# A state-space layer with a routed FFN: packed halves in the sorted table, and half-width tiles for the rest of each expert

## The diff under test

There are three parts. First, the rows go into the sorted table as packed pairs: `high_r` and `r_low_rows` split each batch once, and every 32-bit word of a table row holds an fp16 high and an fp16 low half. The tile's turn then yields both halves, interleaved, and the matmuls read them in place with a step of two elements; `rows_high` and `rows_low` of the tiles fall away. The buffers for loaded rows go from 4 to 2, those for turned rows from 3 to 4. Second, the last full tiles are listed in a pass of their own (53 to 56), and the rest, tiles 57 to 77, has 128 rows each: 57 full and 21 half tiles. Only these wait for the padding rows. Third, the sections of the steps, the order within a section on each engine and the tiles of each step are new; the small bias products move ahead of the first turns. `AT_FIRST` is not used, since `FIRST` is 0.

```diff
-    NT = T * TOP // TT + E - 1
+    NFULL = T * TOP // TT - (E - 1)
+    NT = NFULL + (T * TOP - NFULL * TT) // P + E - 1
-    XA = 4
+    XB = 4
+    XA = 2
...
-    PASS_TILES = {}
-    for i, b in enumerate(PASS_AT):
-        upto = NT if b == NB - 1 else FULL[b]
-        PASS_TILES[b] = range(sum(len(v) for v in PASS_TILES.values()), upto)
-    KMAX = max(len(v) for v in PASS_TILES.values())
-    pass_of = {j: i for i, b in enumerate(PASS_AT) for j in PASS_TILES[b]}
-    placed_by = {j: b for b in PASS_AT for j in PASS_TILES[b]}
+
+    PASSES = list(zip([0] + [FULL[b] for b in PASS_AT], [FULL[b] for b in PASS_AT])) + [(NFULL, NT)]
+    PASS_BATCH = PASS_AT + [NB - 1]
+    REST = len(PASSES) - 1
+    KMAX = max(upto - first for first, upto in PASSES)
+    pass_of = {j: i for i, (first, upto) in enumerate(PASSES) for j in range(first, upto)}
+    placed_by = {j: PASS_BATCH[i] for j, i in pass_of.items()}
+    FIRST_LISTED = [first for first, _ in PASSES]
+
+    def width(j):
+        return TT if j < NFULL else P
+
+    def groups(j):
+        return width(j) // P
+
+    def added(j):
+
+        return sum(16 * groups(q) for q in range(j % 2, j + 1, 2))
...
+        "load_x": 57, "stats_x": 68, "root_x": 71, "norm_x": 72, "turn_x_0": 73, "turn_x_1": 74,
...
+        "low_r": 103, "exponentials": 104, "choose": 106, "ranks": 106, "scatter_0": 110, "place": 110,
+        "scatter_1": 112, "list_tiles": 114, "scatter_2": 115,
     }
-    WEIGHTS_AT = {"load": 30, "squares": 37, "scale": 39, "low": 42}
...
+    START = (0, 12, 24, 36, 48, 60, 71, 83, 95, 107, 120, 132, 144, 156, 168, 180)
+    FIRST = 0
+
+    WEIGHTS_AT = {"load": 80, "squares": 87, "scale": 90, "low": 95}
     WEIGHTS_EVERY = 6
-    TILES_IN_STEP = [0, 0, 0, 2, 4, 4, 4, 4, 4, 3, 4, 3, 5, 4, 3, 5, 4, 4, 14]
-    TILES_FROM = 59
-    GRID = range(max(AT.values()) + SECTIONS * max(NB, len(TILES_IN_STEP) + 1))
+    TILES_IN_STEP = [0, 0, 0, 3, 2, 4, 4, 4, 4, 2, 5, 2, 5, 4, 4, 7, 1, 16, 11]
...
+    def section(name, b):
+        return START[b] + (AT_FIRST if b < FIRST else AT)[name]
+
     def due(name, at):
 
-        b, rest = divmod(at - AT[name], SECTIONS)
-        return (b,) if rest == 0 and AHEAD.get(name, 0) <= b < NB else ()
+        return [b for b in range(AHEAD.get(name, 0), NB) if section(name, b) == at]
...
-    TURN_AHEAD, HIGH_AHEAD, LOW_AHEAD = 3, 3, 2
-    turned_with, high_with = {}, {}
+    TURN_AHEAD = 2
+    turned_with = {}
     load_order, load_from = [], 0
     for j in range(NT):
-        earliest = placed_by[j] * SECTIONS + AT["scatter_2"] + 3
+        earliest = section("scatter_2", placed_by[j]) + 1
         turn = max(3 * j - TURN_AHEAD, 0, min(t for t, at in third_at.items() if at >= earliest + 1))
-        high = max(turn, 3 * j - HIGH_AHEAD)
-        low = max(high, 3 * j - LOW_AHEAD)
-        assert low <= 3 * j, j
-        turned_with.setdefault(turn, []).append(("turn", j))
-        turned_with.setdefault(low, []).append(("low", j))
-        high_with.setdefault(high, []).append(j)
+        assert turn <= 3 * j, j
+        turned_with.setdefault(turn, []).append(j)
...
-        r = [rbuf[i][:, :, 0:D].bitcast(F32) for i in range(2)]
+        r_halves = [rbuf[i][:, :, 0:D].bitcast(F16).rearrange("p c (d h) -> p c d h", h=2) for i in range(2)]
+        r_high = [r_halves[i][:, :, :, 0] for i in range(2)]
+        r_low = [r_halves[i][:, :, :, 1] for i in range(2)]
...
-        xt = [stage[i][:, n, :].bitcast(F16).rearrange("p (k q) -> p k q", k=2 * KI)[:, KI:2 * KI, :]
-                  for i in range(2) for n in range(2)][0:XB]
-        xtf = stage[1][:, 1, I2 // 2:I2].rearrange("p (k t) -> p k t", k=KD)
+        xt_words = [stage[i][:, n, I2 // 2:I2].rearrange("p (k t) -> p k t", k=KD) for i in range(2) for n in range(2)]
+        xt_halves = [v.bitcast(F16).rearrange("p k (t h) -> p k t h", h=2) for v in xt_words]
...
                 i = j % XA
                 if j == 0:
                     sp.wait_ge(s_pad, 16)
-                if j in (v[0] for v in PASS_TILES.values()):
+                if j in FIRST_LISTED:
                     sp.wait_ge(s_tiles, listed(j))
                     for n_ in range(2):
                         sp.wait_ge(s_rows[n_], scattered(placed_by[j], n_))
-                if j == PASS_TILES[NB - 1][0]:
+                if j == NFULL:
                     store_pads()
                     sp.wait_ge(s_padrow, 16 * E)
                 if j >= XA:
                     sp.wait_ge(s_turn, j - XA + 1)
                 at = sp.value_load(tile_row[0:1, j:j + 1], min_val=0, max_val=E * REGION)
                 for q in range(QUADS):
-                    sp.dma_start(xa[i][q * B32:(q + 1) * B32, :, :, :].rearrange("t b k d -> t b (k d)"),
-                                 placed[bass.ds(at, TT), q * KD * B32:(q + 1) * KD * B32].bitcast(F32)
+                    sp.dma_start(xa[i][q * B32:(q + 1) * B32, 0:width(j) // B32, :, :].rearrange("t b k d -> t b (k d)"),
+                                 placed[bass.ds(at, width(j)), q * KD * B32:(q + 1) * KD * B32].bitcast(F32)
                                  .rearrange("(b t) w -> t b w", t=B32)).then_inc(s_xa[i], 16)
 
...
             def add(j):
                 i, n = j % 2, j % TB
-                if j in (v[0] for v in PASS_TILES.values()):
+                if j in FIRST_LISTED:
                     for b in range(placed_by[j] - NX + 1, placed_by[j] + 1):
                         if b >= 0:
                             pool.wait_ge(s_out[b % NX], 16 * (b // NX + 1))
                 pool.wait_ge(s_yout, j + 1)
                 if j >= 1:
-                    pool.wait_ge(s_add[1 - i], 16 * NG * ((j - 1) // 2 + 1))
-                for g in range(NG):
+                    pool.wait_ge(s_add[1 - i], added(j - 1))
+                for g in range(groups(j)):
...
             def normed_r(b):
                 if b >= 1:
                     act.wait_ge(s_tr, KD * b)
+                    act.wait_ge(s_rlo, b)
+                normed(b, 2, r, xb[b % NX], s_r_rstd, s_r)
+
+            def high_r(b):
+                act.wait_ge(s_r, CT * (b + 1))
                 if b >= 2:
                     act.wait_ge(s_rows[b % 2], scattered(b - 2, b % 2))
-                normed(b, 2, r[b % 2], xb[b % NX], s_r_rstd, s_r)
+                act.copy(r_high[b % 2], r[:]).then_inc(s_rhi, 1)
...
-            def rows_high(j):
-                act.wait_ge(s_turn, j + 1)
-                if j >= XB:
-                    act.wait_ge(s_hid, 2 * (j - XB + 1))
-                act.copy(xt[j % XB][:, 0:KD, :], xtf).then_inc(s_xth, 1)
-
...
-                act.activation(act_tile[:, cs, :], gate_bank(j, h)[:, :].rearrange("p (k q) -> p k q", k=2), ACT.Silu,
+                act.activation(act_tile[:, cs, 0:width(j)], gate_bank(j, h)[:, 0:2 * width(j)].rearrange("p (k q) -> p k q", k=2), ACT.Silu,
...
-                    act.wait_ge(s_add[i], 16 * NG * (j // 2))
-                for g in range(NG):
+                    act.wait_ge(s_add[i], added(j - 2))
+                for g in range(groups(j)):
...
+            def r_low_rows(b):
+                dve.wait_ge(s_rhi, b + 1)
+                dve.tensor_tensor(r_low[b % 2], r[:], r_high[b % 2], ALU.subtract).then_inc(s_rlo, 1)
...
+            def list_tiles(i):
+
+                b, last = PASS_BATCH[i], i == REST
+                cols, n = slice(*PASSES[i]), PASSES[i][1] - PASSES[i][0]
                 ch_t.wait()
                 dve.wait_ge(s_rankread, b + 1)
                 if last:
-                    dve.tensor_copy(end_row[:], cnt[0:1, :]).then_inc(s_tiles, 1)
-                ch_t.step(dve.tensor_scalar(cnt_i[:], cnt[0:1, :], float(TT - 1) if last else 0.0, None, ALU.add))
-                ch_t.step(dve.tensor_scalar(upto_i[:], cnt_i[:], 8, None, ALU.logical_shift_right))
+                    dve.tensor_copy(end_row[:], cnt[0:1, :]).then_inc(s_ends, 1)
+                    ch_t.link(dve.tensor_scalar(taken[:], taken[:], float(NG), None, ALU.mult))
+                    ch_t.link(dve.tensor_scalar(shift[:, E:E + 1], shift[:, E:E + 1], float(NG), None, ALU.mult))
+                ch_t.step(dve.tensor_scalar(cnt_i[:], cnt[0:1, :], float(P - 1) if last else 0.0, None, ALU.add))
+                ch_t.step(dve.tensor_scalar(upto_i[:], cnt_i[:], 7 if last else 8, None, ALU.logical_shift_right))
...
-                dve.tensor_scalar(tile_row[:, cols], row_f[:, 0:n], float(TT), float(E * REGION),
+                dve.tensor_scalar(tile_row[:, cols], row_f[:, 0:n], float(P if last else TT), float(E * REGION),
...
                 if j == 0:
                     dve.wait_ge(s_w1_l, E)
-                else:
-                    dve.wait_ge(s_xtl, j)
-                dve.transpose(xtf.rearrange("p k (b t) -> p b k t", t=B32), xa[j % XA][:, :, :, :]).then_inc(s_turn, 1)
-
-            def rows_low(j):
-                dve.wait_ge(s_xth, j + 1)
-                dve.tensor_tensor(xt[j % XB][:, KD:2 * KD, :], xtf, xt[j % XB][:, 0:KD, :],
```

(221 more changed lines are left out.)

19 lines of the change are left out of this document (6 added, 13 removed), and 11 rows, old and new, of tables (AT, AT_FIRST).

## What the kernel has to compute

```python
# x: (16, 512, 256)
x = x + _L0_attn_ref(_layernorm(x), W_in, W_out, A_log, B, C, ln_in_g, ...)
x = x + _L0_ffn_ref(_layernorm(x), w1, w2, router_w)

# _L0_attn_ref: layer norm, x_norm @ W_in.T (256 -> 768) clipped, split in x_ssm and gate,
#   a scan over time of h = h * decay + x_t * B * 0.1, y = h . C,
#   (y * tanh(gate)) @ W_out.T clipped, layer norm
# _L0_ffn_ref, E = 8, TOPK = 2, INTER = 512:
gating = x @ router_w.T
probs = softmax(gating)
topk_w, sel = top_k(probs, 2)
combine = (one_hot(sel, E) * topk_w[..., None]).sum(axis=1)
h = einsum('td,eid->tei', x, w1)           # w1: (8, 1024, 256)
y = h[..., INTER:] * silu(h[..., :INTER])
out = einsum('tei,ehi,te->th', y, w2, combine)   # w2: (8, 256, 512)
```

## The kernel as it stood

| | before |
|---|---|
| time, median of 3 | 987.06 us |
| time of the profiled execution | 984.99 us |
| its span | 983.2 us |
| mean granted TensorE clock | 0.931 of full speed |
| PE busy | 874.7 us (89%) |
| PE weight loads busy | 701.8 us (71%) |
| VectorE busy | 730.0 us (74%) |
| ScalarE busy | 575.6 us (59%) |
| GpSimd busy | 499.2 us (51%) |
| chain that ended last, by engine | PE 56%, DVE 20%, ACT 8%, issue 6% |
| its costliest lines | PE HB L1351, L1352 and L1354, 9% each |

### One profiled run, no edit

One profiled execution on the slowest core, in us unless ns is written; L12 is line 12 of the kernel. 1 busy time (PEld: TensorE's weight loads), 2 busy tenths in 40 slices (PEclk: granted clock), 3 DMA queues, 4 the chain that ended last, 5 costly groups with the idle time before them and its releaser, 6 DMA issues.

```text
span 983.2 us, 25517 instructions
## 1 busy us (share of the span) xinstructions
PE 874.7 (89%) x7033; PEld 701.8 (71%) x7033; DVE 730.0 (74%) x1866; ACT 575.6 (59%) x963; POOL 499.2 (51%) x454
## 2 busy tenths in 40 slices
PE   4847648569899999999999999999999999999994
PEld 3434525436787887778777887788878888888883
DVE  5778797878979797979788978878776655555551
ACT  4686576446656666675757576755555544455441
POOL 3031653633546574748384756655756534343333
PEclk9858667578999999999999999999999999999997
DMA  7352552433365445644654555445646565434410
GB/s 255 71 175 86 152 188 50 109 81 84 94 94 122 77 108 91 140 81 90 108 117 82 114 97 100 94 77 96 105 89 114 93 137 87 71 58 63 70 21 0
DMA packets 160195, 96.86 MB, mean 99 GB/s; under 512 B 105664, under 2 KB 153664, under 8 KB 160064
## 3 DMA queue, kind: packets, MB, share of 16 engines
q0 software_dynamic: 35040, 42.63, 25.2%
q1 hardware_dynamic: 125024, 52.59, 22.2%
HBM read 41.73 MB, written 46.88 MB: 90 GB/s over the span
## 4 chain that ended last, share of the span: by engine, by line
PE 56%; DVE 20%; ACT 8%; issue 6%; POOL 3%; DVEq 3%; ACTq 1%; DMA 1%; SPq 1%; POOLq 0%
PE HB L1351 9%; PE HB L1354 9%; PE HB L1352 9%; PE HB L1366 4%; PE HB L1368 4%; PE HB L1370 4%; DVE stats L827 3%; PE PM L1276 2%; DVEq L1061 2%; ACT rbuf L643 2%; PE PG L1308 2%; DVE stage L1066 2%; PE PU L1253 2%; PE PG L1309 2%; PE PG L1311 2%
## 5 line engine op out<-in xcount | busy, mean ns | idle before, releaser
L607 POOL DMA_INDIRECT out<-stage,tb x142 | 230.8, 1626 | 170.1 <-ACT stage L736 110.8
L1351 PE MATMUL HB<-stage,w1h 128*128 128x256 f16 x1136 | 281.4, 274 | 5.8 <-issue 2.8
L1352 PE MATMUL HB<-stage,w1h 128*128 128x256 f16 x1136 | 281.3, 274 | 0.0
L1354 PE MATMUL HB<-stage,w1l 128*128 128x256 f16 x1136 | 218.5, 274 | 0.0
L1066 DVE SCALAR_TENSOR_TENSOR stage<-HB,up_scale,stage 128x512 f32<-128x512 f32 x142 | 106.3, 748 | 145.3 <-ACT stage L719 101.9
L586 POOL TENSOR_TENSOR rstd<-var,mhalf 128x4 f32<-128x4 f32 x48 | 65.9, 1373 | 257.3 <-DVE var L907 130.6
L576 POOL DMA_INDIRECT placed_rows<-rbuf,slot x128 | 153.7, 1200 | 41.3 <-issue 36.7
L727 ACT CAST stage<-stage 128x512 f16<-128x512 f32 x142 | 87.4, 615 | 136.7 <-DVE stage L1066 136.7
L719 ACT ACTIVATE stage<-HB,w_inv 128x512 f32<-128x512 f32 x142 | 97.4, 686 | 72.9 <-PE HB L1354 60.7
L1351 PEld LDWEIGHTS HB<-stage,w1h 128*128 x1136 | 111.9, 98 | 28.2 <-issue 11.2
L1352 PEld LDWEIGHTS HB<-stage,w1h 128*128 x1136 | 111.8, 98 | 16.6
(11 more groups left out here) (195 smaller groups left out, 1573.6 us busy)
## 6 DMA issues: line engine op xcount, KB each, us to landing
xa<-placed_rows SPq DMA_DIRECT2D x284, 64.0 KB
xb<-x SPq DMA_DIRECT2D x16, 512.0 KB, 4.3
stage<-w_t SPq DMA_DIRECT2D x8, 1024.0 KB, 5.0
xb<-bout POOLq DMA_DIRECT2D x16, 512.0 KB, 6.2
out<-xb SPq DMA_DIRECT2D x16, 512.0 KB, 3.0
stage<-w_t SPq DMA_DIRECT2D x8, 512.0 KB, 5.8
placed_rows<-pad_row SPq DMA_DIRECT2D x9, 266.0 KB, 3.9
out<-stage,tb POOLq DMA_INDIRECT x142, 3.9
```

What stands on the lines that cost most here:

```text
L607: pool.indirect_dma_start(out=out_rows, out_offset=bass.IndirectOffsetOnAxis(ap=tb_token[n][:, g, :], axis=0), in_=y_out[i][:, g, :], in_o ...
L1351: pe.matmul(out_ap, w1h[:, k, cols], xt[i][:, k, :], start=(k == 0), stop=False)
L1352: pe.matmul(out_ap, w1h[:, k, cols], xt[i][:, KD + k, :], start=False, stop=False)
L1354: ins = pe.matmul(out_ap, w1l[:, k, cols], xt[i][:, k, :], start=False, stop=(k == KD - 1))
```

## On the chip

Change in run time: +5.0%.

The changed kernel takes 1036.83 us (median of four runs, 1033.62 to 1036.96), the kernel before 987.03 us on the same chip: a ratio of 1.0501, 95% interval 1.0476 to 1.0525. It is 50 us slower, where 973 us was forecast.

The account below looks back on a forecast made before the run. TensorE was taken to bound the kernel behind the last batch, with the ring setting each half tile's pace: tail 141 to 128 us, 13 us less, splits perhaps 1 us, new order zero; 973 us forecast, range 958 to 987 us.

Parts of the forecast that it names:

- a tile's cost on TensorE: Behind the last batch: 7.85 us per tile of 256 rows, by columns 3.93 us per half tile.
- TensorE bounds the kernel behind the last batch: Last two stretches: TensorE busy for 127.65 of 130 us and 119.39 of 134 us, other engines 77 us at most.
- so what counts is how many rows TensorE still has to take: Last pass: 18 tiles, 141 us, become 4 full and 21 half tiles, by columns 114 us, 27 us less.
- a ring through ScalarE and VectorE: Scaling, silu, product, high half, silu, product, high half per tile: 6.6 us full, about 4.6 us half, over TensorE's 3.93 us.
- its six steps: The ring's steps besides scaling: each saves 0.27 us at half width; one scaling of 0.42 us also goes.
- the gain of 13 us: Tail behind the last batch: 31 + 21 x 4.6 = 128 us instead of 141 us.
- the splits which leave ScalarE and VectorE: Splitting work taken off both engines, beside a full TensorE: gives little, perhaps 1 us.
- The new order: Could move the start, where TensorE isn't full, either way; put at zero.
- GpSimd's adds: In the half tiles: 1.55 us each, one behind another, should just fit.
- The route to a slower kernel: Half tiles' adds wait for the previous landing: period 5.7 us or more, tail 151 us, end near 996 us; slower 0.10.

## Review

### Why the prediction was wrong

The main cause: a tile's cost on TensorE was taken to halve with its rows, 3.93 us for 128 rows in place of 7.85 us, and it doesn't, because the register instructions that work out a tile's weight addresses stay the same. The half tiles took 7.2 us each, almost as long as a full one. With the arithmetic taken away (weights from a fixed expert, register loads kept) they took 5.12 us, and the kernel 993.8 us instead of 1036.83 us.

- That TensorE bounds the kernel behind the last batch was right for full tiles. The step from there to "so what counts is how many rows TensorE still has to take" failed. TensorE's sequencer, which issues the matmuls, works through 40 address instructions and three register loads in every tile, whatever its width. In a half tile the sequencer took about 2.6 us for one part of `hidden` (24 matmuls) with the register load ahead of it, 5.3 us for both parts, and 1.9 us for the last products: 7.2 us. At full width 24 matmuls of 256 columns take 7.86 / 72 x 24 = 2.62 us and the tile 7.86 us, so there the same work just hides. At half width 24 matmuls could take 1.4 us (59 ns each, as measured without the arithmetic), and the sequencer's time stands there in full. The chain of waits of the late tiles before, all TensorE without a gap, couldn't tell a full array alone from one whose sequencer is only just ahead of it; the narrower tile parts them.
- The Trainium skill (TensorE: Matmul & The Clock Gate, section "Wait — 56ns, not 53.3ns?") states about 55.6 ns from matmul to matmul at 128 columns once the array is warm. The trace comes near it without the arithmetic (59 ns) and is far off with it (81 ns), at the same granted clock of 1.00, the 2.4 GHz level.
- That a ring through ScalarE and VectorE would hold a half tile above TensorE's columns was the right mechanism, but not the one that set the end here, and it was mis-sized: 4.6 us forecast, 5.12 us measured once TensorE was out of its way. Each of its six steps was to save 0.27 us at half width; the product did (0.75 to 0.48 us), but silu saved 0.22 us (0.69 to 0.47) and the high half 0.21 us (0.62 to 0.41). The register loads in it didn't shrink; they are 35% of that chain. Even with that ring the tail would be 4 x 8.06 + 21 x 5.12 = 140 us, against the 141 us of 18 full tiles before, so the gain of 13 us would not have come.
- That the splits which leave ScalarE and VectorE give little isn't contradicted: no gain from them shows in any run, though none tests them alone. What took their place was missed: TensorE reads the packed halves with a step of two elements. With consecutive elements a full tile took 7.86 us, with the step 8.06 us, 57 x 0.20 = 11.4 us by tiles; by times 9.6 us (1025.63 us, 40.2 us over the kernel before instead of 49.8 us).
- The Trainium skill (SBUF — State Buffer, section "Door 1: The DMA port swizzle") states that reads which hit a 16-byte line at least twice run at full bandwidth. A step of two fp16 elements hits it four times, so by that rule the step would be free. The 0.20 us per tile are against it, small as they are, and the measurement decides.
- The new order was put at zero. With half tiles and step both undone the kernel took 991.88 us, 6.5 us over the kernel before (ratio 1.0068, 1.0051 to 1.0085). So what is left of the change, the new order, the listing pass of its own for the last full tiles and the table's packing, costs about 6 us. In the trace of that run 2.0 us arise where the two listing passes hold VectorE, and 1.1 us where a tile's scales wait behind the padding rows' stores; the rest stays open.
- GpSimd's adds were expected just to fit, and at 7.2 us a tile they did: GpSimd waited for ScalarE for 5.7 us ahead of an add. The route to a slower kernel that was named, each add waiting for the landing of the one before, didn't happen; the time went past the 996 us of that route for another reason.

By times the 49.8 us are 36.1 us for the half tiles (49.8 - 13.7 with the rest in tiles of 256 rows), 7.2 us for the step (13.7 - 6.5, measured beside the wide rest; 9.6 us beside the half tiles), and 6.5 us for what is left of the change.

### What to carry to other kernels

Before a tile is made narrower, count what doesn't shrink with it on each engine: here 40 address instructions and three register loads on TensorE, and the register loads on ScalarE and VectorE. A gapless TensorE says that it is the limit at this size, not that its time goes with the columns; work out how long its sequencer needs for the same matmuls and compare that with the narrower tile. A change of layout that takes work off engines with slack can put a small cost on the one without, and 0.2 us in each of 57 tiles is more than such work was worth.

### What the runs showed of the hardware that was not expected

Sixteen register instructions between 24 matmuls of 128 columns moved them from 59 to 81 ns from start to start, while as many of them between 24 matmuls of 256 columns left no gap (109 ns each). Register loads that seemed to cost 0.6 us each left no trace once the arithmetic between the matmuls was gone. Reading the moving operand with a step of two fp16 elements cost 0.20 us in the 48 matmuls of 256 columns of a tile, about 4 ns each.
